# A Mamba-2 block with routed experts on eight cores: both halves of the gate projection in a row, the products inside the body's tiles behind them

## The chip, the cores and the metric

One Trainium2 chip, all eight cores, one program. Each core takes one half of one of the four sequences and writes its own 256 rows of the output; nothing is exchanged between cores. The metric is the time in device microseconds of the slowest core.

## What is computed

For four sequences of 512 tokens of width 512 the layer computes a Mamba-2 mixer (128 heads of 64 channels, 8 groups, state size 128), adds its normalised output to the input, then a linear layer with two of eight low-rank experts per token, added in the same way. The mixer, which takes nearly all of the time, is

```python
proj = input_states @ in_proj_w.T            # gate, x|B|C, dt
xBC  = silu(causal_conv4(xBC) + conv_b)
scores  = (C_i . B_j) * exp(cum_i - cum_j) * dt_j      # j <= i, per head
y_intra = scores @ x
y_inter = (C * exp(cum)) @ prev                        # prev: carried state
y = y_intra + y_inter + D * x
g = y * silu(gate)
g = g * rsqrt(mean(g*g over a group) + eps) * norm_w
out = g @ out_w.T
```

## The kernel before

**Tiling.** A core holds 512 tokens: a prefix of 256 (zeros for the first half of a sequence) and its body of 256, in tiles of 128. Channels are on the partitions. The 8192 channels of the mixer are walked in 32 steps of 256 channels ("duos" of two tiles of 128 channels, four heads). A group has four duos, so B and C are projected once in four steps.

**Products in two parts.** A projection is exact to nearly fp32 by splitting weights and activations into a high and a low fp32r part: three products for each of four slices of 128 inputs, 12 matmuls for one tile of 128 channels (`product`, lines 476 to 484). For x these have 512 columns, for the gate only the body's 256 (`project_gate`, lines 511 to 518: one call for each of the duo's two tiles, both into one PSUM bank; the wait for the weights and for the bank stands in the first call, the count of `item` in the second).

**The other steps on TensorE**, all plain fp32: `turn` (L524) transposes hsT, the convolved x. `carry` (L535, L541) makes the carried states. `within` (L552) is `scores @ x` inside the two tiles of the body, 16 matmuls with 64 stationary columns each, 128 partitions by 64 columns of the array, into the bank pY. It waits for the masked scores of its duo (`s_ok`), for `xs_ok` and for the bank (`y_ok`). `across` (L565) is `C @ prev` into the bank pI. It waits for `state_ok`. `output` (L580) multiplies the gated result of the duo before by out_w in pO.

**The order on TensorE** is written out by hand in the loop from line 798. In step k it is: turn (two tiles) of duo k, projection of x for duo k+1 (two tiles), carry(k), gate half 0 of duo k+1, within(k), gate half 1 of duo k+1, across(k), in some steps B and C or their products, output(k-1). Step 0 has the two gate halves in a row (lines 804, 805). Step 31 has no projections left and its own order: turn, output of duo 29 for the first tile (line 807), within(31), carry(31), output of duo 29 for the second tile, `across_last` (L616), `output_before` (L599, duo 30), and the rest of the tail. Step 30 has no output, so its across(30) is followed at once by turn of step 31.

**The other engines** run lists of their own in program order and meet by semaphores.
- VectorE (DVE) in step k: `scale_x` (L1245, xs from the turned x, gives `xs_ok`), `scores` (L1236, the product of two SBUF tiles, gives `s_ok`), the convolutions, `advance` (L1224, L1229, gives `state_ok`), `lo_o` (L1180), `skip` (L1305, reads pY, waits for `intra`, which within's last matmul gives, and gives `y_ok`), `fade` (L1266, reads pI after across). From step 30 its order is scores(30), two convolutions, advance(30), skip(60), skip(61), scores(31), fade(30), scale_x(62), scale_x(63), weigh_last (L1255), lo_o(60), skip(62), skip(63), gate_skip (L1272), advance(31).
- GpSimd (POOL): the low parts of the weights (L1642), xw (L1652), `gate` (L1669 adds yi to y after fade, L1672 multiplies by the gate), `lo` (L1684), and at the end gate_decay (L1680).
- ScalarE (ACT): the first tap of the convolution, the high parts, the exponentials, SiLU. `silu_gate` reads the finished gate bank.
- SyncE (SP) issues all DMAs in order. The load of the decay rows S for step k+3 waits for `intra` of step k, the load of ecb behind it for fade(k).

Of the kernel before, what the change touches and what calls it, by code (L numbers as in the profile page):

```python
# [51 lines left out]
def layer(nc, a, dr, out):  # L52

    with ExitStack() as ctx:
# [133 lines left out]
        def is_duo(d):  # L188
            return 0 <= d < ND
# [64 lines left out]
        def w_of(kind, q):  # L254
            if kind in "bc":
                return 0 if q == 0 else w_of("g", DPG * (q - 1) + 2) + 1
            d = q // 2 if kind == "x" else q
            before = sum(1 for k in range(d - 1) if bc_of(k) is not None)
            return 1 + 2 * d + (kind == "g") + before
# [82 lines left out]
        with nc.Block() as block:  # L342
# [92 lines left out]
            def _(pe):  # L435
                def bank_free(key):

                    if behind[key] is None:
                        return
                    kind, q = behind[key]  # L440
                    if kind in ("x", "b", "c"):
                        pe.wait_ge(conved, conv_at[kind, q] + 1)
                    elif kind == "g":
                        pe.wait_ge(gated, q + 1)
                    elif kind == "t":
                        pe.wait_ge(xs_ok, q + 1)
                    elif kind == "st":
                        pe.wait_ge(state_ok, q + 1)
                    elif kind == "s":
                        pe.wait_ge(gm_ok, q + 1)  # L450
                    elif kind == "bt":
                        pe.wait_ge(bt_ok, q + 1)
                    elif kind == "q":
                        pe.wait_ge(ss_ok, q + 1)
                    elif kind == "pt":
                        pe.wait_ge(x_copy, q + 1)
                        pe.wait_ge(x_hi, q + 1)
                    elif kind == "pd":
                        pe.wait_ge(z_ok, q // 2 + 1)
                    elif kind == "pr":  # L460
                        pe.wait_ge(fall_ok, 1)
                    elif kind == "pc":
                        pe.wait_ge(neg_ok, 1)
                    elif kind == "pq":
                        pe.wait_ge(cumT_ok, 1)
                    elif kind == "i":
                        pe.wait_ge(last_faded, q + 1)
                    elif kind == "ft":
                        pe.wait_ge(f_xT, q + 1)
                        pe.wait_ge(f_hi, q + 1)  # L470
                    elif kind == "fr":
                        pe.wait_ge(low_ok, q + 1)
                    elif kind == "fl":
                        pe.wait_ge(lowT_ok, q + 1)

                def product(dst, w, part, first, end):

                    m = 0
                    for k in range(KT):
                        for wl, xl in ((0, 0), (0, 1), (1, 0)):  # L480
                            mm = pe.matmul(dst, Wc[:, w % NW, wl, part, k, :], xT[:, xl, k, first:end],  # L481
                                           start=(m == 0), stop=(m == 3 * KT - 1))
                            m += 1
                    return mm

                def project(kind, q):
                    w = w_of(kind, q)
                    part = q % 2 if kind == "x" else "bc".index(kind)
                    first = PRE - HALO if kind == "c" else 0
                    pe.wait_ge(wc_lo, w + 1)  # L490
                    bank_free((kind, q))
                    product(bank_of[kind, q][:, 0:SEQ - first], w, part, first, SEQ).then_inc(item, 1)
# [18 lines left out]
                def project_gate(d, j):  # L511
                    w = w_of("g", d)
                    if j == 0:
                        pe.wait_ge(wc_lo, w + 1)
                        bank_free(("g", d))
                    mm = product(bank_of["g", d][:, j * BODY:(j + 1) * BODY], w, j, PRE, SEQ)
                    if j == 1:
                        mm.then_inc(item, 1)

                def turn(q):  # L520
                    pe.wait_ge(hs_ok, q // 2 + 1)
                    bank_free(("t", q))
                    for c in range(CH):
                        mm = pe.transpose(bank_of["t", q][:, c * P:(c + 1) * P],  # L524
                                          hsT[:, q // 2 % 2, q % 2, c * P:(c + 1) * P], ident[:, :])
                    mm.then_inc(item, 1)
# [30 lines left out]
                def across(d):  # L557
                    g = d // DPG
                    pe.wait_ge(state_ok, d + 1)
                    pe.wait_ge(c_ok, g + 1)  # L560
                    if d > 0:
                        pe.wait_ge(inter_ok, d)
                    for j in range(2):
                        for c in range(BC):
                            mm = pe.matmul(pI[:, (j * BC + c) * P:(j * BC + c + 1) * P], prev[:, c, j * P:(j + 1) * P],  # L565
                                           CT[:, g % 2, c * P:(c + 1) * P], start=True, stop=True)
                    mm.then_inc(inter, 1)

                def output(d, tiles=range(BC)):
                    g, p = divmod(d, DPG)  # L570
                    pe.wait_ge(g_hi, d + 1)
                    pe.wait_ge(g_lo, d + 1)
                    pe.wait_ge(wo_lo, 2 * d + 2)
                    for c in tiles:
                        if p == 0 and g > 0:
                            pe.wait_ge(acc_ok, BC * (g - 1) + c + 1)
                        m = 0
                        for j in range(2):
                            for gl, wl in ((0, 0), (0, 1), (1, 0)):
                                mm = pe.matmul(pO[c][:, :], gT[:, d % 2, gl, (j * BC + c) * P:(j * BC + c + 1) * P],  # L580
                                               Wo[:, d % NO, j, wl, :],
                                               start=(p == 0 and m == 0), stop=(p == DPG - 1 and m == 5))
                                m += 1
                        mm.then_inc(o_mm, 1)
# [213 lines left out]
                for k in STEPS:  # L798
                    if is_duo(k) and k != 1:
                        turn(2 * k)  # L800
                        turn(2 * k + 1)
                    if k == 0:
                        project("x", 3)
                        project_gate(1, 0)
                        project_gate(1, 1)
                    if k == ND - 1:
                        output(k - 2, (0,))
                    if is_duo(k + 1) and k > 0:
                        project("x", 2 * k + 2)
                        project("x", 2 * k + 3)  # L810
                    if k == ND - 1:
                        within(k)
                    if is_duo(k):
                        carry(k)
                    if is_duo(k + 1) and k > 0:
                        project_gate(k + 1, 0)
                    if k == ND - 1:
                        output(k - 2, (1,))
                    if is_duo(k) and k < ND - 1:
                        within(k)  # L820
                    if is_duo(k + 1) and k > 0:
                        project_gate(k + 1, 1)
                    if k == 0:
                        turn(2)
                        turn(3)
                    if is_duo(k) and k < ND - 1:
                        across(k)
                    if k == ND - 1:
                        across_last()
                    if bc_of(k) is not None:  # L830
                        project("b", bc_of(k))
                        project("c", bc_of(k))
                    if score_of(k) is not None:
                        score(score_of(k))
                        turn_b(score_of(k))
                    if k == ND - 1:
                        output_before()
                    elif is_duo(k - 1) and k not in (ND - 2, ND):
                        output(k - 1)
                    if k < ND and done_by(k) is not None:  # L840
                        sum_squares(done_by(k))
# [975 lines left out]
```

## Time and profile before

| | |
|---|---|
| median of 3 runs | 586.29 us (586.24 to 586.63) |
| the profiled execution's own time | 586.18 us |
| its span, slowest core (core 0) | 584.2 us |
| spans of the eight cores | 582.9 to 584.2 us |
| PE busy | 573.0 us, 98% |
| ACT, DVE, POOL busy | 477.6, 443.9, 379.9 us |
| share of PE in the chain that ended last | 90% |

Times in the trace are from the start of the span on core 0. In the timeline a row merges like instructions that follow each other: start, duration from the first start to the last end, engine, line, operation, tiles, count, and in square brackets the idle time of the engine before it. Ends of matmuls are modelled and overlap the next start, so lengths of stretches on PE are taken from start to start. The number of a step is the k of the loop.

### The profile page before, as it was taken

How to read it: one execution, taken by the hardware profiler on the slowest of the kernel's cores; microseconds unless marked ns; L12 is line 12 of the kernel's file. 1: busy time of each engine (PE TensorE's matmuls, PEld its weight loads, DVE VectorE, ACT ScalarE, POOL GpSimd, SP SyncE). 2: the span in 40 equal slices, each digit the busy share in tenths (PEclk: the TensorE clock that was granted, in tenths of full speed). 3: DMA queues.
4: the chain of work that ended last, by engine and by line, in shares of the span. 5: the costliest groups of instructions: out<-in, count | busy, mean ns of one | idle time of the engine just before them, and what ended most of it. 6: DMA issues, size and time to landing. Idle time of an engine off the chain costs nothing.

```text
span 584.2 us, 10300 instructions; the slowest of 8 cores (582.9 to 584.2 us)
## 1 busy us (share of the span) xinstructions
PE 573.0 (98%) x3626; PEld 494.1 (85%) x3626; DVE 443.9 (76%) x696; ACT 477.6 (82%) x784; POOL 379.9 (65%) x264
## 2 busy tenths in 40 slices
PE   7999999999999999999999999999999999999996
PEld 7788788888888888888888888888888888888884
DVE  6978767788776967779676967679677887678976
ACT  4799798896889788896899868897988968899722
POOL 3337657787677657796577767776577876776621
PEclk9999999999999999999999999999999999999989
DMA  7787736565477645656655854558355654780000
GB/s 190 227 197 186 206 103 175 143 159 160 125 157 158 163 119 146 146 161 162 135 160 163 255 152 130 143 147 196 95 175 145 165 146 127 163 172 11 0 1 36
DMA packets 27730, 84.70 MB, mean 145 GB/s; under 512 B 3616, under 2 KB 4640, under 8 KB 27552
## 3 DMA queue, kind: packets, MB, share of 16 engines
q1 hardware_dynamic: 27680, 84.06, 55.5%
q8 instruction: 29, 0.48, 0.3%
q14 instruction: 21, 0.17, 0.1%
HBM read 83.26 MB, written 0.79 MB: 144 GB/s over the span
## 4 chain that ended last, share of the span: by engine, by line
PE 90%; ACT 3%; DVE 3%; POOL 1%; issue 1%; DMA 1%; POOLq 0%; DVEq 0%; ACTq 0%
PE pA L481 49%; PE pO L580 14%; PE pY L552 5%; PE pI L565 5%; PE pA L535 5%; PE pA L524 5%; PE pA L541 2%; PE pO L481 1%; PE pO L632 1%; DVE conv_b L1208 1%; PE pA L666 1%; ACT Wc L939 1%; PE pA L641 1%; DMA xin<-in_x 1%; PE pI L756 0%
## 5 line engine op out<-in xcount | busy, mean ns | idle before, releaser
L481 PE MATMUL pA<-xT,Wc 128*128 128x256 f32 (+2 forms) x1692 | 320.2, 342 | 0.9 <-DVE conv_b L1208 0.8
L481 PEld LDWEIGHTS pA<-xT,Wc 128*128 128x128 f32 x1692 | 261.6, 188 | 40.2 <-issue 5.1
L1642 POOL TENSOR_TENSOR Wc<-raw,Wc 128x1024 fp32r<-128x1024 f32 x70 | 167.6, 2400 | 142.6 <-ACT Wc L939 131.7
L1208 DVE SCALAR_TENSOR_TENSOR conv<-pA,par,conv 128x511 f32<-128x511 f32 x186 | 137.8, 747 | 9.6 <-ACT conv L883 5.1
L1180 DVE SCALAR_TENSOR_TENSOR Wo<-raw,par,Wo 128x512 fp32r<-128x512 f32 x64 | 62.1, 1007 | 60.2 <-ACT Wo L958 60.2
L580 PE MATMUL pO<-Wo,gT 128*128 128x512 f32 x360 | 91.3, 402 | 0.3 <-issue 0.3
L883 ACT ACTIVATE conv<-pA,par 128x512 f32<-128x512 f32 x62 | 48.1, 776 | 51.4 <-PE pA L481 51.3
L918 ACT ACTIVATE S<-S,neg 128x128 f32<-128x128 f32 x256 | 78.0, 389 | 0.0
L580 PEld LDWEIGHTS pO<-Wo,gT 128*128 128x128 f32 x360 | 65.7, 189 | 14.2 <-issue 0.5
L1236 DVE TENSOR_TENSOR S<-S,Gm 128x1024 f32<-128x1024 f32 x32 | 48.4, 1513 | 34.4 <-ACT S L924 34.3
L939 ACT ACTIVATE Wc<-raw 128x1024 fp32r<-128x1024 f32 x71 | 73.8, 1049 | 0.0
L1672 POOL TENSOR_TENSOR y<-y,sgate 128x512 f32<-128x512 f32 x31 | 50.2, 1618 | 4.4
L1245 DVE TENSOR_TENSOR xs<-pA,scale 128x512 f32<-128x512 f32 x64 | 41.2, 685 | 12.2 <-PE pA L524 11.7
L1684 POOL TENSOR_TENSOR gT<-y,gT 128x512 fp32r<-128x512 f32 x31 | 43.6, 1408 | 8.9 <-ACT gT L972 8.9
L1669 POOL TENSOR_TENSOR y<-y,yi 128x512 f32<-128x512 f32 x31 | 47.5, 1533 | 0.0
L958 ACT ACTIVATE Wo<-raw,par 128x512 fp32r<-128x512 f32 x64 | 42.4, 710 | 1.1 <-PE pO L580 1.1
L924 ACT ACT_TABLE_LOAD x31 | 39.8, 1283 | 0.6
L1652 POOL TENSOR_TENSOR xw<-xs,fall 128x256 f32<-128x256 f32 x31 | 29.2, 943 | 16.6 <-DVE xs L1245 16.6
L552 PE MATMUL pY<-S,xs 128*64 128x128 f32 x512 | 35.0, 279 | 0.4 <-DVE S L1236 0.4
L924 ACT ACTIVATE S<-S 128x1024 f32<-128x1024 f32 x32 | 34.0, 1061 | 0.3
L890 ACT ACTIVATE hsT<-conv 128x1024 f32<-128x1024 f32 x32 | 33.8, 1057 | 0.3
L524 PE MATMUL pA<-ident,hsT 128*128 128x128 f32 x256 | 33.9, 274 | 0.0
(197 smaller groups left out, 708.0 us busy)
## 6 DMA issues: line engine op xcount, KB each, us to landing
raw<-in_wc SPq DMA_DIRECT2D x71, 512.0 KB, 5.3
raw<-in_wo SPq DMA_DIRECT2D x32, 512.0 KB, 5.4
S<-scratch_cum SPq DMA_DIRECT2D x32, 512.0 KB, 6.5
ecb<-scratch_ec SPq DMA_DIRECT2D x64, 128.0 KB, 6.6
xin<-in_x SPq DMA_DIRECT2D x4, 256.0 KB, 4.0
base<-in_base SPq DMA_DIRECT2D x1, 1024.0 KB, 8.7
raw<-in_wc SPq DMA_DIRECT2D x2, 256.0 KB, 6.9
out<-acc SPq DMA_DIRECT2D x2, 256.0 KB, 2.0
```

Source lines behind the costliest of these rows:

```text
L481: mm = pe.matmul(dst, Wc[:, w % NW, wl, part, k, :], xT[:, xl, k, first:end], start=(m == 0), stop=(m == 3 * KT - 1))
L524: mm = pe.transpose(bank_of["t", q][:, c * P:(c + 1) * P], hsT[:, q // 2 % 2, q % 2, c * P:(c + 1) * P], ident[:, :])
L552: mm = pe.matmul(pY[h * HD:(h + 1) * HD, (j * BC + c) * P:(j * BC + c + 1) * P], xs[:, d % 2, PC + c, j * P + h * HD:j * P + (h + 1) * HD] ...
L580: mm = pe.matmul(pO[c][:, :], gT[:, d % 2, gl, (j * BC + c) * P:(j * BC + c + 1) * P], Wo[:, d % NO, j, wl, :], start=(p == 0 and m == 0), ...
L918: ins = act.activation(S[:, d % NS_BUF, h, j, c, :], S[:, d % NS_BUF, h, j, c, :], ACT.Relu, bias=neg[:, 4 * d + 2 * j + h, c:c + 1])
L924: act.activation(S[:, d % NS_BUF, :, :, :, :].rearrange("p h j c i -> p (h j c i)"), S[:, d % NS_BUF, :, :, :, :].rearrange("p h j c i -> ...
L939: act.activation(Wc[:, w % NW, 0, :, :, :].rearrange("p t k c -> p (t k c)"), raw[:, n % NRAW, :, :].rearrange("p t c -> p (t c)"), ACT.Co ...
L1180: dve.scalar_tensor_tensor(out=Wo[:, d % NO, j, 1, :], in0=raw[:, raw_at["o", d] % NRAW, j, :], scalar=norm_of(q), in1=Wo[:, d % NO, j, 0, ...
L1208: ins = dve.scalar_tensor_tensor(out=dst[:, skip:], in0=bank_of[kind, q][:, halo + skip - s:halo + width - s], scalar=tap_of(kind, q, TAPS ...
L1236: dve.tensor_tensor(part, part, Gm[:, g % 2, :, :].rearrange("p c i -> p (c i)").unsqueeze(1).broadcast_to([P, 4, BODY]), ALU.mult).then_i ...
L1642: pool.tensor_tensor(Wc[:, w % NW, 1, :, :, :].rearrange("p t k c -> p (t k c)"), raw[:, n % NRAW, :, :].rearrange("p t c -> p (t c)"), Wc ...
L1672: pool.tensor_tensor(y[:, d % 2, :], y[:, d % 2, :], sgate[:, d % 2, :], ALU.mult).then_inc(g_ok, 1)
```

## The change

It moves one call. In the steps 1 to 30 the second half of the gate projection comes directly behind the first, and within(k) behind both, directly ahead of across(k). Steps 0 and 31 are as before, and so is the order on every other engine.

```diff
@@ -814,12 +814,11 @@
                         carry(k)
                     if is_duo(k + 1) and k > 0:
                         project_gate(k + 1, 0)
+                        project_gate(k + 1, 1)
                     if k == ND - 1:
                         output(k - 2, (1,))
                     if is_duo(k) and k < ND - 1:
                         within(k)
-                    if is_duo(k + 1) and k > 0:
-                        project_gate(k + 1, 1)
                     if k == 0:
                         turn(2)
                         turn(3)
```

## Rows read from the trace of the kernel before

**Rows 1.** The page: busy time, share and instructions; granted clock in 40 slices.

```profile
PE 573.0 (98%) x3626; PEld 494.1 (85%) x3626; DVE 443.9 (76%) x696; ACT 477.6 (82%) x784; POOL 379.9 (65%) x264
...
PEclk9999999999999999999999999999999999999989
```

**Rows 2.** The waits: who waited for whom, us in total, times, longest.

```profile
PEld pA L481 <- issue: 5.1, 30, 0.2
```

**Rows 3.** The timeline of PE in step 16, from carry to output.

```profile
306.12 1.02 PE L535 MATMUL pA<-xs,Bt 128*128 128x256 f32 x4
...
307.23 1.76 PE L481 MATMUL pA<-xT,Wc 128*128 128x256 f32 x12
308.92 1.09 PE L552 MATMUL pY<-S,xs 128*64 128x128 f32 x16
309.94 1.68 PE L481 MATMUL pA<-xT,Wc 128*128 128x256 f32 x12
311.46 1.05 PE L565 MATMUL pI<-CT,prev 128*128 128x128 f32 x8
312.27 3.05 PE L580 MATMUL pO<-Wo,gT 128*128 128x512 f32 x12
```

**Rows 4.** The timeline of PE in step 0: both gate halves in a row.

```profile
38.49 2.99 PE L481 MATMUL pA<-xT,Wc 128*128 128x256 f32 x24
```

**Rows 5.** The timeline of DVE in step 16: the skips.

```profile
313.66 0.86 DVE L1305 SCALAR_TENSOR_TENSOR y<-hsT,par,pY 128x256 f32<-128x256 f32 x2
```

**Rows 6.** The timeline in step 17: scores beside POOL's addition.

```profile
319.42 1.29 POOL L1669 TENSOR_TENSOR y<-y,yi 128x512 f32<-128x512 f32 x1
...
319.76 2.04 DVE L1236 TENSOR_TENSOR S<-S,Gm 128x1024 f32<-128x1024 f32 x1 [1.64 <-ACT S L924]
```

**Rows 7.** The timeline of step 30, within to the addition of duo 30.

```profile
541.76 1.09 PE L552 MATMUL pY<-S,xs 128*64 128x128 f32 x16
...
543.26 0.86 DVE L1305 SCALAR_TENSOR_TENSOR y<-hsT,par,pY 128x256 f32<-128x256 f32 x2
544.04 1.22 DVE L1236 TENSOR_TENSOR S<-S,Gm 128x1024 f32<-128x1024 f32 x1
...
544.76 1.64 POOL L1684 TENSOR_TENSOR gT<-y,gT 128x512 fp32r<-128x512 f32 x1 [4.15 <-ACT gT L972]
...
545.39 0.69 DVE L1266 TENSOR_TENSOR yi<-pI,ecb 128x512 f32<-128x512 f32 x1
...
546.00 1.28 DVE L1245 TENSOR_TENSOR xs<-pA,scale 128x512 f32<-128x512 f32 x2
546.36 1.29 POOL L1669 TENSOR_TENSOR y<-y,yi 128x512 f32<-128x512 f32 x1
```

**Rows 8.** The timeline of step 31, from the first output tile to across.

```profile
546.50 1.64 PE L580 MATMUL pO<-Wo,gT 128*128 128x512 f32 x6 [0.27 <-issue]
...
547.31 0.62 DVE L1255 TENSOR_TENSOR xw<-xs,fall 128x256 f32<-128x256 f32 x1
547.79 1.28 POOL L1672 TENSOR_TENSOR y<-y,sgate 128x512 f32<-128x512 f32 x1
547.86 1.76 DVE L1180 SCALAR_TENSOR_TENSOR Wo<-raw,par,Wo 128x512 fp32r<-128x512 f32 x1
...
548.08 1.09 PE L552 MATMUL pY<-S,xs 128*64 128x128 f32 x16
549.03 1.73 POOL L1680 TENSOR_TENSOR ecb<-ecb,sgate 128x512 f32<-128x512 f32 x1
...
549.10 1.13 PE L535 MATMUL pA<-xs,Bt 128*128 128x256 f32 x4
...
550.44 0.87 DVE L1272 TENSOR_TENSOR y<-y,sgate 128x512 f32<-128x512 f32 x1
...
551.67 0.42 DVE L1229 TENSOR_TENSOR prev<-pA,prev 128x256 f32<-128x256 f32 x1
...
552.23 0.53 PEld L616 LDWEIGHTS pA<-CT,prev 128*128 128x128 f32 x4
```

## The prediction

> **What bounds the kernel now.** I read the busy times and the granted clock first: PE is busy for 98% of the span, at full clock in all slices but the last but one [rows 1]. So only three things can move the time: how long PE's own work takes in another order, a new wait of PE, or the clock. Next I read PE's waits. The only regular one before projection matmuls is 30 times 0.17 us [rows 2]. That is once for each of the steps 1 to 30, and the timeline shows where: PE's weight load behind within(k). Then I read the PE timeline of one inner step, start to start [rows 3], for the lengths of the moved pieces, and at last the timeline of all engines in steps 30 and 31 [rows 7, 8], because there the order around the moved call is different and DVE is no longer ahead of PE.
>
> **Steps 1 to 30 on PE: nothing.** No matmul, weight load, wait or DMA is added; within(k) and the second gate half change places. In step 16 the first half takes 308.92 - 307.23 = 1.69 us, within 1.02, the second half 309.94 to 311.46 = 1.52, across 0.81, in all 5.04 us [rows 3]. Two halves in a row show what a half costs without a change of work ahead of it: 24 matmuls in 2.99 us, less some 0.16 by which the last one's end overlaps its successor, are 0.118 us each, 1.41 for twelve [rows 4]. So the second half pays 1.52 - 1.41 = 0.11 us for standing behind within, whose matmuls use half of the array's columns: its first weights can't be loaded ahead (the 0.17 of [rows 2]). In the new order the half doesn't pay this, and across does, as it is now the one behind within. How much across pays, no row shows. The nearest rows for fp32 work behind within are carry in step 31, 1.13 us for the four matmuls that take 1.02 in an inner step [rows 3, 8], so again 0.11. I take 0.11: 5.04 us before, 1.69 + 1.41 + 1.02 + 0.92 = 5.04 after. The entry into within is from a gate half in both orders. The change between fp32 and fp32r costs nothing that I can see: the second half, within its 1.52, passes into across with no gap. Bounds: if across paid nothing, each of 30 steps gained 0.11, 3.3 us in all; if it paid 0.22, they lost 3.3. The row of carry stands for the middle.
>
> **Steps 1 to 29, the others: hidden.** within(k) ends 12 x 0.118 = 1.41 us later. Its readers are the skips. In step 16 they begin at 313.66, within ends at 308.92 + 1.09 = 310.01 [rows 3, 5]: 3.65 us of cover, and no inner step has clearly less, so 2.2 remain. across(k) and fade(k) keep their times, so do `state_ok` and `inter_ok`. SyncE's load of S for step k+3 waits for within(k), and in every fourth step that wait is the last one; ecb's load and the weights queued behind it wait for fade(k) in any case, and the S rows are first read two steps later: no cost. The gate bank is full 1.1 us earlier, but ACT reaches `silu_gate` after it anyway: no gain.
>
> **Step 30: a stall that passes into the tail.** Here there is no such cover.
> 1. within(30) ends at 541.76 + 1.09 = 542.85 and the skips begin 0.41 later, behind advance(30) [rows 7]. With 1.41 more, within ends at 544.26; the skips run 544.30 to 545.16.
> 2. scores(31) follows on DVE. Before it ran 544.04 to 545.26 [rows 7], ahead of POOL's lo(29), which started at 544.76, took 1.64 and ended 1.14 after the scores' end. The other way round is in [rows 6]: POOL's addition is first, 319.42 to 320.71, and scores, begun at 319.76, takes 2.04 and ends at 321.80, 1.09 after POOL's end. So these two engines take turns for operations on two SBUF tiles. After the change POOL is first: lo(29) at 544.76 takes about 1.29 (the time of such an operation with nothing in its way, [rows 7]) and ends at 546.05, and scores(31) ends at 547.14 in place of 545.26.
> 3. fade(30) and the two scale_x follow at 0.08 before each end, 0.69 and 1.28 long [rows 7]: 547.06 to 547.74, 547.66 to 548.94. Before, they ended at 546.08 and 547.28.
> 4. PE: the output of duo 29 needs lo(29), which is now earlier, so it ends no later than 548.14 [rows 8]. within(31) needs scale_x(63): it starts at about 549.0 in place of 548.08, PE stands 0.9 us or a little more.
> 5. POOL's addition for duo 30 waited for lo(29) and began at 546.36 [rows 7]. Now it waits for fade(30) and begins at 547.79: +1.43.
> 6. From there to advance(31) DVE and POOL alternate without slack [rows 8]: weigh_last ends 0.28 after the addition, L1672 begins again behind it, lo_o(60) stretches to 1.76 and ends 0.55 after L1672, POOL's L1680 ends 1.14 after that, gate_skip 0.55 after L1680 (550.76 to 551.31), then advance(31) ends at 552.09. I move all of it by 1.43: `state_ok` at 553.52.
> 7. `across_last` loads its first weights of the second tile at 552.23, 0.14 after `state_ok` [rows 8]. Now it waits until about 553.57: +1.34. That takes in the 0.9 of point 4. Behind it PE runs without a wait to the last output, so the 1.34 reach the end.
>
> Sum: 0 + 0 + 1.34. On the profiled execution 586.18 + 1.34 = 587.52; the median of the three runs is 0.11 higher, so 587.63, I say 587.6.
>
> The alternation in point 2 is also a rule of the Trainium skill, page "SBUF — State Buffer", section "SBUF: two separate sides": VectorE and GpSimd share a pair of ports under an exclusive lock, and the loser blocks for the whole instruction. What it adds to the rows is only the order, whoever starts first, and the two rows have it in both directions.
>
> **Rivals.** A measurement here can tell about 0.2%, 1.17 us: over 587.46 is slower, under 585.12 faster.
> - *DVE late by its own wait alone.* If POOL does not take its turn ahead of scores(31), DVE's chain is 1.04 us late at the skips, less 0.13 that it had idle ahead of fade, so 0.91 at advance(31), and PE 0.91 - 0.09 = 0.82: 587.1, not slower by the bound. It decides for this one if the skips start before POOL's 544.76 leaves scores room, that is if within moves by under 1.0 us. Against it: 1.41 is twelve matmuls of a known length. 0.17.
> - *Order of work is cheaper.* Behind within, across hides its first weights, since its matmuls are short anyway. Up to 3.3 us gained in the steps, less 1.34: 584.3; half of it, 586.0. Against it: the carry row, and 0.11 is about the length of one short matmul in either. 0.07 that it comes under the bound.
> - *Nothing.* Some order that I misread keeps DVE ahead in step 30: 586.3. 0.05.
> - *The clock falls once in the tail.* PE now stands about 0.9 and then 0.5 us between turn, output, within, carry and across_last, and across(30), turn(62) and turn(63) follow within(30) directly. In the last but one slice of 14.6 us a tenth to two of clock were lost already [rows 1], so 1.5 us or more: 586.29 + 1.34 + 1.5 = 589.1. Against it: step 0 has within, turns and waits together and kept full clock. The Trainium skill, page "TensorE: Matmul & The Clock Gate", section "Part 4: PE-mode transpose", says that transposes don't count as busy for the clock gate in the way of matmuls; by that rule the stretch of step 30 would be a likelier place for a fall than I give it. 0.12.
>
> **How the numbers follow.** The forecast has 0.59, with a spread of its own of 587.3 to 588.0 (the modelled ends, other cores, a cold stretch that falls on another core). The range 586.5 to 588.5 holds it and the first rival, and the smaller clock losses; left out are the gain, the nothing and a full clock loss, some 0.2. Slower: most of the forecast (0.52) and the clock (0.12), 0.64. Same: the first rival, the nothing, the forecast's lower end, 0.30. Faster: 0.06.
>
> **What would show it.** Right: in the inner steps 24 gate matmuls, then within and across, and step 16's stretch again 5.04 us from the gate's start to output's; skips in step 30 at 544.3, scores(31) stretched to about 2.0 us, within(31) at 549.0 with a wait for DVE's xs, the second tile of across_last waiting for DVE's prev until 553.6, and everything behind it 1.34 later. Wrong: an inner step longer or shorter by over 0.02 us, scores(31) at 1.22, a wait of DVE for within in an inner step, or a second cold stretch.

## The result and the profile after

| | before | after |
|---|---|---|
| median | 586.75 us (22 runs) | 587.50 us (22 runs) |
| ratio | | 1.0017, 95% interval 1.0010 to 1.0025 |
| span, slowest core | 584.2 us | 585.7 us |
| PE busy | 573.0 us, 98% | 573.0 us, 98% |

The changed kernel is slower by 0.17%, about 1.0 us, with an interval of 0.6 to 1.5 us. Ratios leave out slow runs, in which the cores of one die show a lower clock; one of the 22 of the changed kernel was such a run. The forecast was 587.6 us, 1.34 us above before. Run again beside the changed kernel, the kernel before has a median 0.46 us above the three runs that the prediction had.

The line numbers of the changed kernel are one lower from line 823 on. Its page is of core 5, whose rows stand 0.38 us later in step 16 than those of core 0 before, and 0.13 us later in step 30. So stretches are compared, not times.

**Inner steps.** The PE timeline of step 16 of the changed kernel, the counterpart of [rows 3]:

```profile
307.61 3.17 PE L481 MATMUL pA<-xT,Wc 128*128 128x256 f32 x24
310.71 1.09 PE L552 MATMUL pY<-S,xs 128*64 128x128 f32 x16
311.74 1.16 PE L565 MATMUL pI<-CT,prev 128*128 128x128 f32 x8
312.65 3.05 PE L580 MATMUL pO<-Wo,gT 128*128 128x512 f32 x12
```

From the gate's start to output's it is 312.65 - 307.61 = 5.04 us, as before. All 24 gate matmuls are in one row: 310.71 - 307.61 = 3.10, which is 1.69 + 1.41. Across takes 1.16 where it took 1.05: it now pays the 0.11 us for its weights. The waits and the groups of like matmuls over the whole span show that the cost only changed its owner (core 5 here, core 0 in [rows 2]):

```profile
PEld pI L565 <- issue: 4.1, 24, 0.2
...
PEld pI L565 <- DVE prev L1228: 1.6, 7, 0.3
```

```profile
L481 PE MATMUL pA<-xT,Wc 128*128 128x256 f32 x768 | 100.0, 286 | 0.0
...
L565 PE MATMUL pI<-CT,prev 128*128 128x128 f32 x248 | 35.9, 288 | 0.2
```

The 0.17 us stand ahead of across's weight load now, and across's busy time is 35.9 us where the kernel before had 32.7, 3.2 us more or 0.11 in each of 30 steps. The gate's matmuls are shorter by the same 0.11 a step from start to start. Their busy time fell by more, from 109.0 to 100.0 us, as it also held the overlap of each row's last matmul with what followed, and two rows became one. So the two busy times don't add up to the stretch; the stretch itself is the measure.

Not every step takes 5.04 us. On core 5 the gate's row is 0.11 us shorter in 11 of the 30 steps, as in step 4, where from gate to output it is 111.24 - 106.30 = 4.94 us:

```profile
106.30 3.07 PE L481 MATMUL pA<-xT,Wc 128*128 128x256 f32 x24
...
111.24 0.95 PE L580 MATMUL pO<-Wo,gT 128*128 128x512 f32 x3
```

These are rows with a closer spacing of their matmuls (last section); the kernel before has such rows too. From the first turn of step 1 to the first turn of step 31 the eight cores take 500.27 to 501.08 us before (median 500.59) and 500.03 to 500.99 us after (median 500.54). Over all thirty steps the change costs and gains nothing that these traces show.

**Steps 30 and 31.** The timeline of the changed kernel, the counterpart of [rows 7, 8]:

```profile
539.09 1.03 PE L535 MATMUL pA<-xs,Bt 128*128 128x256 f32 x4
```

```profile
543.30 1.09 PE L552 MATMUL pY<-S,xs 128*64 128x128 f32 x16
...
544.44 0.87 DVE L1304 SCALAR_TENSOR_TENSOR y<-hsT,par,pY 128x256 f32<-128x256 f32 x2 [0.97 <-PE pY L552]
...
544.89 1.28 POOL L1683 TENSOR_TENSOR gT<-y,gT 128x512 fp32r<-128x512 f32 x1 [4.08 <-ACT gT L971]
...
545.23 2.02 DVE L1235 TENSOR_TENSOR S<-S,Gm 128x1024 f32<-128x1024 f32 x1
...
547.17 0.68 DVE L1265 TENSOR_TENSOR yi<-pI,ecb 128x512 f32<-128x512 f32 x1
...
547.77 1.27 DVE L1244 TENSOR_TENSOR xs<-pA,scale 128x512 f32<-128x512 f32 x2
547.93 1.26 POOL L1668 TENSOR_TENSOR y<-y,yi 128x512 f32<-128x512 f32 x1 [1.76 <-DVE yi L1265]
...
549.14 1.09 PE L552 MATMUL pY<-S,xs 128*64 128x128 f32 x16 [1.23 <-issue]
...
553.25 0.42 DVE L1228 TENSOR_TENSOR prev<-pA,prev 128x256 f32<-128x256 f32 x1
...
553.73 0.52 PEld L616 LDWEIGHTS pA<-CT,prev 128*128 128x128 f32 x4 [0.34 <-DVE prev L1228]
...
554.20 2.12 PE L599 MATMUL pO<-Wo,gT 128*128 128x512 f32 x8
```

Read it downwards. DVE stands 0.97 us for within. By the time its skips are done POOL's lo runs, so scores of duo 31 is stretched from 1.22 us to 2.02 and ends 1.08 us after POOL's end. fade is late, so POOL stands 1.76 us ahead of its addition. within(31) has to wait for xs: PE stands 1.23 us. At last the second tile of across waits for prev. From carry(30) to within(31) it is 549.14 - 539.09 = 10.05 us; before, carry(30) began at 538.96 in the row below and within(31) at 548.08 [rows 8], 9.12. From carry(30) to `output_before` it is 554.20 - 539.09 = 15.11 us, before 13.74: 1.37 us more.

The kernel before:

```profile
538.96 1.03 PE L535 MATMUL pA<-xs,Bt 128*128 128x256 f32 x4
...
552.70 3.05 PE L599 MATMUL pO<-Wo,gT 128*128 128x512 f32 x12
```

The other cores show the same: from carry(30) to `output_before` it is 13.73 to 13.75 us on the eight cores before and 15.10 to 15.11 on the eight after.

### The profile page after: what moved, and what is told of

Its sections match the earlier page's. It is cut to its first block, busy times and chain, and to the rows that moved or that the text cites. A ratio compares the mean times of both kernels' runs of the same rounds, so it can differ in the third digit from the quotient of the medians.

```text
span 585.7 us, 10300 instructions; the slowest of 8 cores (584.4 to 585.7 us)
## 1 busy us (share of the span) xinstructions
PE 573.0 (98%) x3626; PEld 493.8 (84%) x3626; DVE 445.2 (76%) x696; ACT 477.6 (82%) x784; POOL 379.8 (65%) x264
## 4 chain that ended last, share of the span: by engine, by line
PE 87%; DVE 4%; ACT 4%; DMA 2%; issue 1%; POOL 1%; POOLq 0%; SPq 0%; DVEq 0%; ACTq 0%
PE pA L481 46%; PE pO L580 13%; PE pI L565 6%; PE pY L552 5%; PE pA L524 4%; PE pA L535 4%; PE pA L541 2%; DMA S<-scratch_cum 1%; PE pO L632 1%; DVE conv_b L1207 1%; ACT S L917 1%; DMA xin<-in_x 1%; PE pA L666 1%; ACT Wc L938 1%; PE pA L641 1%
## 5 line engine op out<-in xcount | busy, mean ns | idle before, releaser
L481 PE MATMUL pA<-xT,Wc 128*128 128x256 f32 (+2 forms) x1692 | 311.0, 339 | 0.9 <-DVE conv_b L1207 0.9
L481 PEld LDWEIGHTS pA<-xT,Wc 128*128 128x128 f32 x1692 | 258.8, 188 | 35.0 <-POOL Wc L1641 1.3
L565 PE MATMUL pI<-CT,prev 128*128 128x128 f32 x248 | 35.9, 288 | 0.2
L565 PEld LDWEIGHTS pI<-CT,prev 128*128 128x128 f32 x248 | 30.0, 191 | 5.7 <-issue 4.1
```

## The experiments

The theory after the result: the inner steps are neutral, and all of the loss is made in step 30, where the later within meets a VectorE without slack; GpSimd's turn ahead of the scores makes it larger. The rivals: the order costs something in every step; the clock or something that has nothing to do with step 30.

| | median | ratio to before | 95% interval |
|---|---|---|---|
| inner steps only | 586.25 us | 0.9996 | 0.9987 to 1.0005 |
| step 30 only | 587.57 us | 1.0025 | 1.0015 to 1.0036 |
| changed kernel, scores first | 586.18 us | 0.9996 | 0.9986 to 1.0006 |
| kernel before, scores first | 586.54 us | 0.9999 | 0.9990 to 1.0008 |
| lo earlier | 587.24 us | 1.0005 | 0.9996 to 1.0015 |
| within split in two | 594.95 us | 1.0141 | 1.0123 to 1.0159 |
| within ahead of both halves | 587.06 us | 1.0006 | 0.9997 to 1.0016 |
| the same, scores first | 586.97 us | 1.0007 | 0.9998 to 1.0016 |

The medians of before beside them are 586.77 us for the first four and 586.49 us for the last four.

### Which steps make the loss

Inner steps only, against the changed kernel:

```diff
                     if is_duo(k + 1) and k > 0:
                         project_gate(k + 1, 0)
-                        project_gate(k + 1, 1)
+                    if is_duo(k + 1) and 0 < k < ND - 2:
+                        project_gate(k + 1, 1)
...
                         within(k)
+                    if k == ND - 2:
+                        project_gate(k + 1, 1)
```

> The change in the steps 1 to 29 only; step 30 keeps the order of before (gate half, within, gate half). Theory (all of the loss is DVE's late chain of step 30, the inner steps cost nothing): the time of before, ratio 1.000 within 0.0005; step 30 from carry to carry 10.1 us as before. Rival 1 (the order in the inner steps costs or saves something for each step): off 1.000 by 29 times up to 0.11 us, 0.9945 to 1.0055. Rival 2 (the loss has nothing to do with step 30, it is the clock or the program's layout): about 1.0017 again.

Measured 0.9996 (0.9987 to 1.0005). Step 30 is as before: from carry(30) to within(31) it is 548.58 - 539.46 = 9.12 us.

```profile
539.46 1.02 PE L535 MATMUL pA<-xs,Bt 128*128 128x256 f32 x4
...
544.54 1.22 DVE L1238 TENSOR_TENSOR S<-S,Gm 128x1024 f32<-128x1024 f32 x1
...
548.58 1.09 PE L552 MATMUL pY<-S,xs 128*64 128x128 f32 x16
```

Step 30 only, against the kernel before:

```diff
                         project_gate(k + 1, 0)
+                    if k == ND - 2:
+                        project_gate(k + 1, 1)
...
-                    if is_duo(k + 1) and k > 0:
+                    if is_duo(k + 1) and 0 < k < ND - 2:
                         project_gate(k + 1, 1)
```

> The change in step 30 only; the steps 1 to 29 keep the order of before. Theory: the whole loss, 1.2 to 1.4 us, ratio 1.0015 to 1.0025, step 30 from carry to carry 11.1 us, scores of duo 31 at 2.0 us beside GpSimd's lo. Rival 1 (the inner steps made the loss): 1.000. If the inner steps saved a little in the changed kernel, this one is a little slower than it.

Measured 1.0025 (1.0015 to 1.0036), 1.5 us. Its timeline of the tail is that of the changed kernel: scores of duo 31 at 2.01 us, and 554.86 - 539.75 = 15.11 us from carry(30) to `output_before`.

```profile
539.75 1.02 PE L535 MATMUL pA<-xs,Bt 128*128 128x256 f32 x4
...
545.90 2.01 DVE L1238 TENSOR_TENSOR S<-S,Gm 128x1024 f32<-128x1024 f32 x1
...
554.86 1.41 PE L599 MATMUL pO<-Wo,gT 128*128 128x512 f32 x5
```

So one of the thirty moved calls makes the whole loss, and 29 make none. The intervals of the two don't meet.

### What in step 30 makes it

Scores ahead of the skips, on VectorE alone, once in the changed kernel and once in the kernel before:

```diff
-                skip(2 * k)
-                skip(2 * k + 1)
                 scores(k + 1)
+                skip(2 * k)
+                skip(2 * k + 1)
                 fade(k)
```

> The changed kernel, with DVE's scores of duo 31 ahead of the two skips of duo 30, so that DVE has work while it waits for the later within. Theory: scores at 543.3 to 544.5 of step 30, before GpSimd's lo begins, 1.22 us long; skips end at about 545.4 and fade follows with no delay; all of the loss is gone and some 0.2 to 0.3 us more, as GpSimd's lo is no longer blocked: ratio to before 0.9993 to 1.000. Rival (PE itself is slower in the new order, or the clock): 1.0015 to 1.002 stays.

> The kernel before with the same edit of DVE's order alone. Theory: there within is early, so the only gain is GpSimd's lo of duo 29 without its wait (1.64 to 1.28 us): the output of duo 29 begins 0.3 us sooner, ratio 0.9993 to 1.000, the same as the changed kernel with this edit to within 0.0005. Rival (the change itself costs time elsewhere): faster than the changed kernel with this edit by 0.001 or more.

Measured 0.9996 (0.9986 to 1.0006) and 0.9999 (0.9990 to 1.0008): the loss is gone from the changed kernel, with within as late as ever. The timeline of the first of the two:

```profile
539.91 1.02 PE L535 MATMUL pA<-xs,Bt 128*128 128x256 f32 x4
...
544.21 1.21 DVE L1235 TENSOR_TENSOR S<-S,Gm 128x1024 f32<-128x1024 f32 x1
545.34 0.86 DVE L1304 SCALAR_TENSOR_TENSOR y<-hsT,par,pY 128x256 f32<-128x256 f32 x2
...
553.39 2.82 PE L599 MATMUL pO<-Wo,gT 128*128 128x512 f32 x11
```

The scores take the time in which VectorE would stand, the skips find within finished, and carry(30) to `output_before` is 13.48 us, 0.26 less than in the kernel before. In the kernel before with the same edit it is 553.02 - 539.60 = 13.42:

```profile
539.60 1.02 PE L535 MATMUL pA<-xs,Bt 128*128 128x256 f32 x4
...
553.02 1.18 PE L599 MATMUL pO<-Wo,gT 128*128 128x512 f32 x4
```

Over the eight cores it is 13.38 to 13.47 us in the first and 13.42 to 13.47 in the second, so the late within costs nothing once scores goes first. The 0.3 us are in both traces; the timing doesn't resolve them, so no version is shown to beat the kernel before.

ScalarE's high part ahead of its SiLU in step 30 of the changed kernel. `square` of duo 30 writes where that SiLU reads. In the changed kernel the chain of semaphores that starts at the high part orders the two; with the high part first it doesn't, so `square` gets a wait of its own:

```diff
-                silu_x(k + 1)
                 hi(k - 1)
+                silu_x(k + 1)
                 silu_gate(k + 1)
...
+                    if d == ND - 2:
+                        act.wait_ge(hs_ok, ND)
                     act.activation(dst, y[:, d % 2, :], ACT.Square, scale=GW ** -0.5).then_inc(squared, 1)
```

> The changed kernel; in step 30 ScalarE does the high part of duo 29 ahead of the SiLU of x of duo 31, so that GpSimd's lo of duo 29 is over before DVE's scores of duo 31. It tells the two parts of the loss apart. Theory (0.8 us are DVE's later skips, 0.5 us the turn that GpSimd takes ahead of scores): scores(31) 1.22 us long again, within(31) about 0.3 us later than in the kernel before instead of 0.9, the second tile of across_last some 0.5 to 0.6 us later instead of 1.3; ratio to before 1.0003 to 1.0010, 0.6 to 0.8 us faster than the changed kernel. Rival (the wait for within alone makes all of it): as the changed kernel, 1.0017 to 1.0025.

Measured 1.0005 (0.9996 to 1.0015). That interval overlaps the one of the changed kernel, so the split of the loss is read from the timeline:

```profile
539.06 1.02 PE L535 MATMUL pA<-xs,Bt 128*128 128x256 f32 x4
...
542.48 1.29 POOL L1685 TENSOR_TENSOR gT<-y,gT 128x512 fp32r<-128x512 f32 x1 [1.76 <-ACT gT L971]
...
544.41 0.87 DVE L1306 SCALAR_TENSOR_TENSOR y<-hsT,par,pY 128x256 f32<-128x256 f32 x2 [0.98 <-PE pY L552]
545.21 1.22 DVE L1237 TENSOR_TENSOR S<-S,Gm 128x1024 f32<-128x1024 f32 x1
...
548.32 1.09 PE L552 MATMUL pY<-S,xs 128*64 128x128 f32 x16 [0.59 <-issue]
...
553.37 2.82 PE L599 MATMUL pO<-Wo,gT 128*128 128x512 f32 x11
```

VectorE waits as long for within, 0.98 us, but GpSimd's lo is over 1.4 us before scores begins, and scores takes 1.22 us. The stretch is 14.31 us (14.19 to 14.31 on the eight cores), 0.57 above before. So of the 1.37 us 0.80 go when lo is out of the way, and 0.57 stay with the wait for within. within(31) is only 0.14 later than before (548.32 - 539.06 = 9.26 us against 9.12), not the 0.3 I expected.

The 0.57 is not the whole price of the wait. The early lo also mends something of the kernel before: there lo, stretched to 1.64 us beside the scores, held back POOL's addition, which began at 546.36, 0.28 us after fade's end [rows 7]. Against the kernel before with scores first, where nothing holds the addition either, the wait costs 14.31 - 13.42 = 0.89 us (0.87 by the medians of the eight cores).

### What an entry into within costs

The order of before, with within cut in two around the second gate half in the steps 1 to 29:

```diff
-                def within(d):
+                def within(d, js=range(2)):
...
-                    for j in range(2):
+                    for j in js:
...
-                    mm.then_inc(intra, 1)
+                    if 1 in js:
+                        mm.then_inc(intra, 1)
...
                     if is_duo(k) and k < ND - 1:
-                        within(k)
+                        within(k, range(2) if k in (0, ND - 2) else (0,))
                     if is_duo(k + 1) and k > 0:
                         project_gate(k + 1, 1)
+                    if 0 < k < ND - 2:
+                        within(k, (1,))
```

> The kernel before with within split in the steps 1 to 29: its first eight matmuls ahead of the second gate half, its last eight behind it. No matmul more, but one more entry into half of the array's columns and one more exit a step. Theory: an entry and an exit cost together about 0.35 us (in the kernel before 1.459 us from the last matmul ahead of within to the second one behind it, where the matmuls' own spacing makes 1.11), so 29 x 0.35 = 10.2 us: ratio about 1.017. Rival (the order of PE's work is free, only waits cost): 1.000 to 1.002. Both would explain why the change itself, with as many entries and exits as before, costs nothing in the inner steps.

Measured 1.0141 (1.0123 to 1.0159), 8.3 us or 0.29 a step, not 10.2. Step 16 of its PE timeline:

```profile
310.48 1.03 PE L535 MATMUL pA<-xs,Bt 128*128 128x256 f32 x4
...
313.28 0.66 PE L552 MATMUL pY<-S,xs 128*64 128x128 f32 x8
313.87 1.68 PE L481 MATMUL pA<-xT,Wc 128*128 128x256 f32 x12
315.47 0.66 PE L552 MATMUL pY<-S,xs 128*64 128x128 f32 x8
316.06 1.16 PE L566 MATMUL pI<-CT,prev 128*128 128x128 f32 x8
316.98 3.04 PE L581 MATMUL pO<-Wo,gT 128*128 128x512 f32 x12
```

From carry to output this step is 6.50 us, before it is 312.27 - 306.12 = 6.15 [rows 3]: 0.35, as expected. The traces show where the rest of the 10.2 us goes. In each of the steps 2 to 29 the stretch from the gate's start to the first matmul behind across is 0.34 to 0.37 us longer (mean of the eight cores), and 0.08 in step 1, where across had waited for the state in the kernel before; in all that is 10.1 us. But in every fourth step turn had to wait for ScalarE's hsT in the kernel before, and with longer steps it no longer does (the first row is of before, the second of this run):

```profile
PEld pA L524 <- ACT hsT L890: 2.3, 11, 0.3
```

```profile
PEld pA L524 <- ACT hsT L893: 0.3, 1, 0.3
```

That gives 0.9 us back. From step 1 to step 31 it is 9.05 us, within the interval of the ratio, 7.2 to 9.3 us. So PE's order is not free: an entry into the narrow matmuls and an exit cost about a third of a microsecond. The change kept their number, and that is why it cost nothing in the inner steps.

### within ahead of both halves

```diff
+                    if is_duo(k) and k < ND - 1:
+                        within(k)
                     if is_duo(k + 1) and k > 0:
                         project_gate(k + 1, 0)
                         project_gate(k + 1, 1)
                     if k == ND - 1:
                         output(k - 2, (1,))
-                    if is_duo(k) and k < ND - 1:
-                        within(k)
```

> Both gate halves in a row as in the changed kernel, but within ahead of them, so that it is earlier, not later. Theory (only the lateness of within in step 30 costs): no loss, ratio 0.9985 to 1.0005; in step 1 within waits some 0.7 us for scores, and in step 30 the skips wait for advance as before. Rival (the two halves in a row, or across with no gate half ahead of it, cost): 1.0015 or more. If the gate halves' matmuls keep their spacing of 0.113 us over all 24 in some steps, 0.3 us come back.

> The one before with scores of duo 31 ahead of the skips of duo 30 on DVE as well. Theory: another 0.2 to 0.3 us, ratio 0.998 to 1.000; it would be the fastest of the versions, if any difference can be measured. Rival: as the one before, since what ends last is then not this chain.

Measured 1.0006 (0.9997 to 1.0016) and 1.0007 (0.9998 to 1.0016). Both medians of the ratio lie just above what I expected, and the second is no faster than the first by the ratio; the intervals hold both the expected values and a small loss. The tail is as in the kernel before, 552.78 - 539.05 = 13.73 us in the first of the two, so an early within has no stall there; in the second it is 13.46 to 13.50 us on the eight cores, which the timing doesn't resolve. In step 1 PE waits for the scores, 0.46 us where I had expected some 0.7:

```profile
52.91 0.59 PE L541 MATMUL pA<-xw,Bt 128*128 128x256 f32 x2
53.97 1.09 PE L552 MATMUL pY<-S,xs 128*64 128x128 f32 x16 [0.46 <-DVE S L1235]
54.99 3.00 PE L481 MATMUL pA<-xT,Wc 128*128 128x256 f32 x24
57.83 1.05 PE L565 MATMUL pI<-CT,prev 128*128 128x128 f32 x8
```

From the first turn of step 1 to that of step 31 it is 501.00 us (median of the eight cores, 500.94 to 501.14), 0.4 more than the 500.59 before. That is about this wait, and enough for the 0.06%.

## Why the prediction was right, point by point

**PE in the inner steps: nothing.** Right in sum and in the price of across. In step 16 the stretch is 5.04 us in both. The one price that no row of before showed, what across pays behind within, was taken from carry in step 31 as 0.11 us and is 0.11 (1.16 against 1.05). But one sign that the prediction had named for being wrong did show: an inner step shorter by over 0.02 us, 4.94 us in step 4. It had taken one spacing of the gate's matmuls, 0.118 us, for all rows, and there are two. That this leaves the sum at nothing (500.54 us against 500.59) owes something to luck: a row in the closer spacing saves 0.11 us after, over 24 matmuls, and 0.05 before, over twelve, and turn's waits give a part of it back.

**The other engines in the inner steps: hidden.** Right. With the change in these steps alone the ratio is 0.9996, and VectorE has no wait for within in them. The least cover is 2.22 us in the changed kernel; 2.2 was forecast.

**Step 30.** Right in its order and nearly in every size. Measured from carry(30), which began 0.13 us later in the changed kernel's trace: within(31) was forecast 0.9 us later and is 0.93; scores of duo 31 was forecast stretched to some 2.0 us and takes 2.02; the first matmul of `output_before` was to be 1.34 later and is 1.37. PE's wait ahead of within(31) is 1.23 us, as the output of duo 29 starts 0.36 us sooner after carry(30); point 4 had "0.9 us or a little more". The first rival, VectorE late without GpSimd's turn, was priced at 0.82 us. The run with lo early shows 0.57 against before, but it also frees the 0.28 us by which lo held back POOL's addition in the kernel before, and 0.82 - 0.28 = 0.54. The rival's own case, scores ahead of a lo that is still in the way, was not run, so its price is neither shown nor refuted.

**The sum.** 1.34 us forecast, 1.37 in the trace, 1.0 (0.6 to 1.5) by the ratio. The time forecast, 587.6 us, is 0.1 from the median, but partly by luck: the larger set of runs moved the median of before from 586.29 to 586.75 us, and the changed kernel's stayed at 0.75 above that.

**The chances.** The likeliest class was slower by over 0.2%, at 0.64, and the ratio is 0.17%, on the near side of that bound. With a forecast 0.17 us beyond a bound, and a result known to 0.4 us, 0.64 was too much. The step alone, measured at 1.0025, would have been beyond it.

**The rivals.** A cheaper order of work is refuted by the inner steps alone (0.9996, against 0.9945 had nothing been paid behind within). Nothing at all is refuted by the interval. The clock in the tail: a stretch at half clock, 3.4 us long, falls late in the tail on some cores in both kernels, on cores 0 and 3 before and 4 and 5 after, each time behind the stall and not in it. On these cores it is 31.5 to 31.6 us from `output_before` to the end, where it is 30.9 to 31.0 on most of the others. So the half clock costs about 0.6 us there, on the slowest core of either profiled execution, and doesn't make their difference. In the stall itself the clock stayed full. The windows of the changed kernel's core 5 (us, then the busy time of PE, its weight loads, DVE, ACT and POOL, the granted clock, DMA):

```profile
541.00:556.00 15.00, 13.62 (x103) 11.49 (x102) 13.78 (x21) 10.20 (x15) 8.47 (x6) 1.00 0.00 0
560.00:563.40 3.40, 3.40 (x13) 2.92 (x13) 1.61 (x4) 0.00 (x0) 0.70 (x1) 0.56 0.00 0
```

The Trainium skill, page "TensorE: Matmul & The Clock Gate", section "Part 4: PE-mode transpose", says that transposes don't count as busy for the clock gate in the way of matmuls. This trace doesn't show it at work: the eight transposes of step 31 take 0.95 us here, with six matmuls and then 1.23 us of idle PE behind them, and the granted clock stays at 1.00. They are few, so this is no test of the rule.

## What to carry to other kernels

A call that moves inside a loop written by hand is as good as its worst step: read the slack of each reader in the first and the last steps, where the order around the call is another one, and not only in the steady ones. When a wait reappears on an engine, look for independent work that can go ahead of the waiting instruction; here two lines of VectorE's order took the whole loss back. Two engines that take turns for their operands make a small delay a large one when it changes who is first.

## What the hardware showed that I had not expected

The 256-column fp32r matmuls of the gate run at two spacings, 0.118 us and 0.113 us, and keep the one with which they begin to the end of the row. The changed kernel on core 0, steps 4 and 8, the last 17 gate matmuls of each:

```profile
106.75 2.16 PE L481 MATMUL pA<-xT,Wc 128*128 128x256 f32 x17
...
108.84 1.09 PE L552 MATMUL pY<-S,xs 128*64 128x128 f32 x16
```

```profile
173.81 2.09 PE L481 MATMUL pA<-xT,Wc 128*128 128x256 f32 x17
175.83 1.09 PE L552 MATMUL pY<-S,xs 128*64 128x128 f32 x16
```

Less the 0.28 us of the last one these are 1.88 and 1.81 us for sixteen spacings, at full clock in both. With both halves in a row a fast start holds for 24 matmuls and not for 12, so a step gains up to 0.1 us now and then. Directly behind within the closer spacing is rare: none of the 240 such rows of the kernel before on its eight cores has it, and 6 of the 240 with within ahead of both halves. Of all other rows 106 of 256 have it before, and 86 of 256 in the changed kernel. I have no cause for it. The forecast took the wider spacing alone, and the closer one is not large enough to show in the sum.
